# Cross attention two steps at a time, with a shared transposed tile

**Profile.** How to read it: one execution, slowest core, us unless ns; L and a number is a source line. 1 busy time by engine, 2 the same in 40 slices (tenths; PEclk the granted TensorE clock), 3 DMA queues, 4 the chain that set the end, 5 groups by cost and what they waited for, 6 DMA issues and landing times.

```text
span 242.7 us, 5239 instructions
## 1 busy us (share of the span) xinstructions
PE 231.8 (96%) x2032; PEld 197.1 (81%) x2032; DVE 131.1 (54%) x348; ACT 115.6 (48%) x262; POOL 59.1 (24%) x94
## 2 busy tenths in 40 slices
PE   7899999999999999999869989999999999999992
PEld 6799866787777777777754568899998999999991
DVE  3798656546444545446234462322447766868672
ACT  0559621343323232331224320855952878878860
POOL 2668454333444242430130001511200000000000
PEclk9999999999999999999999999999999999999998
DMA  5976000000000000009741405080027488988401
GB/s 162 330 252 223 5 4 0 3 0 3 0 3 0 4 0 3 0 11 228 290 155 31 169 5 171 11 310 29 3 86 256 151 265 286 316 294 282 148 3 47
DMA packets 20864, 27.53 MB, mean 113 GB/s; under 512 B 5464, under 2 KB 16480, under 8 KB 20832
## 3 DMA queue, kind: packets, MB, share of 16 engines
q1 hardware_dynamic: 20480, 26.88, 33.8%
q10 hardware_dynamic: 352, 0.22, 0.3%
HBM read 26.84 MB, written 0.26 MB: 112 GB/s over the span
## 4 chain that ended last, share of the span: by engine, by line
PE 87%; DVE 4%; ACT 2%; POOL 2%; issue 2%; DMA 1%; DVEq 0%; SPq 0%
PE bank L746 12%; PE bank L1119 10%; PE bank L737 9%; PE bank L1195 6%; PE bank L796 6%; PE bank L775 5%; PE bank L761 4%; PE bank L1060 3%; PE bank L1087 3%; PE bank L698 3%; PE bank L679 3%; PE bank L1067 3%; PE bank L1094 3%; PE bank L1201 3%; PE bank L969 2%; PE bank L1049 2%
## 5 line engine op out<-in xcount | busy, mean ns | idle before, releaser
L586 POOL TENSOR_SCALAR p_sb<-p_sb,rrec 128x320 f32<-128x320 f32 x30 | 32.2, 1085 | 49.8 <-DVE rrec L1663 49.8
L1330 ACT ACTIVATE p_sb<-s_sb,nmax_s 128x320 f32<-128x320 f32 x32 | 17.7, 555 | 40.4 <-DVE nmax_s L1649 40.4
L1119 PE MATMUL bank<-xg,eW 128*128 128x128 f32 x224 | 26.2, 275 | 0.0
L1119 PEld LDWEIGHTS bank<-xg,eW 128*128 128x128 f32 x224 | 25.6, 192 | 0.3 <-issue 0.3
L1678 DVE COPY v_ctx<-bank 128x512 f32<-128x512 f32 x16 | 11.1, 691 | 21.9 <-PE bank L746 21.9
L1649 DVE CUSTOM_DVE_ANT_0 s_sb<-bank,neg_mask 128x320 f32<-128x320 f32 x32 | 14.4, 488 | 10.5 <-PE bank L761 10.3
L1506 ACT ACTIVATE hT<-bank,vec_cols 128x128 f32<-128x128 f32 x56 | 18.3, 364 | 3.5 <-PE bank L1119 1.6
L1946 DVE TENSOR_TENSOR eW_low<-eW,eW_high 128x2048 fp32r<-128x2048 f32 x7 | 16.0, 2291 | 3.2 <-ACT eW_high L1512 3.2
L737 PE MATMUL bank<-xT_high,Wk_high 128*128 128x256 f32 x80 | 17.7, 302 | 0.0
L1320 ACT ACTIVATE kT<-bank 128x512 f32<-128x512 f32 x16 | 9.5, 600 | 14.8 <-PE bank L737 14.8
L775 PEld LDWEIGHTS bank<-ident,p_sb 128*128 128x128 f32 x96 | 10.3, 140 | 7.5 <-issue 7.4
(11 more groups left out here) (244 smaller groups left out, 484.2 us busy)
## 6 DMA issues: line engine op xcount, KB each, us to landing
eW<-in_L_ffn_W SPq DMA_DIRECT2D x16, 1024.0 KB, 5.5
aW<-in_L_attn_W SPq DMA_DIRECT2D x2, 1024.0 KB, 6.5
Wq<-in_L_xattn_Wq SPq DMA_DIRECT2D x2, 512.0 KB, 6.1
Wk<-in_L_xattn_Wkv SPq DMA_DIRECT2D x2, 512.0 KB, 7.4
keys<-in_ctx SPq DMA_DIRECT2D x4, 256.0 KB, 3.3
Wv<-in_L_xattn_Wkv SPq DMA_DIRECT2D x1, 1024.0 KB, 8.2
Wout<-in_L_xattn_Wout SPq DMA_DIRECT2D x1, 1024.0 KB, 8.7
aWV<-in_L_attn_W_V SPq DMA_DIRECT2D x2, 512.0 KB, 6.4
```

Of the source, the lines that this page charges most:

```text
L586: pool.tensor_scalar(here, here, rrec[:, j:j + 1], None, ALU.mult).then_inc(p_scaled, 1)
L1119: last = pe.matmul(bank[f % 4][:, 0:tokens], eW1[k][:, d, f * P:(f + 1) * P], tokens_in[:, d, :], start=(d == 0), stop=(d == DT - 1))
L1330: act.activation(p_sb[:, b % 2, j, data_cols(b)], s_sb[:, j, :], ACT.Exp, bias=nmax_s[:, j:j + 1], scale=-1.0, accum_out=rsum[:, n:n + 1]) ...
```

**Old kernel.**

| what | of the page |
|---|---|
| profiled execution, its span | 244.48 us, 242.7 us |
| TensorE matmuls busy | 231.8 us (96%) |
| VectorE, ScalarE, GpSimd busy | 131.1, 115.6, 59.1 us |
| key chunks L737, 240 matmuls | 17.7 + 16.0 + 16.1 us |
| transposes L775, 96 | 13.9 us |
| scaling on GpSimd L586, 30 | 32.2 us, 1085 ns each |
| exponentials L1330, 32 | 17.7 us, 555 ns each |
| copies of key chunks L1320, 16 | 9.5 us, 600 ns each |
| copies of transposes L1656, 30 | 15.3 us, 550 ns each |

**Reference program.**

```python
xn = layer_norm(x, g1, b1)                  # context
ln_lat = layer_norm(latents, g2, b2)
q = ln_lat @ Wq
k, v = jnp.split(jnp.concatenate([xn, ln_lat], axis=1) @ Wkv, 2, axis=-1)
...
weight = jnp.einsum('bhld,bhnd->bhln', q * scale, k * scale)
weight = jnp.where(full_mask[:, None, None, :], weight, neg)
weight = jax.nn.softmax(weight.astype(jnp.float32), axis=-1)
out = jnp.einsum('bhln,bhnd->bhld', weight, v)
return out.transpose(0, 2, 1, 3).reshape(b, l, heads * dim_head) @ Wout
```

**Patch.** Two steps make a round. In a round TensorE does both scores, then the four or five chunks of both steps, both transposes and both value products; the softmax of a round runs while its chunks are projected, and the transposes go into the banks of the scores. The probabilities of the two `j` lie side by side in 640 columns, five tiles; the middle tile holds the latents' 64 keys of both. For this, the keys of `j` = 1 begin with the latents, so a key chunk is copied in two halves of 64 partitions, and products with the shared tile take 64 rows; a copy of the latents' values with its halves swapped is made by DMA. VectorE copies two transposed tiles and ScalarE three.

```diff
+    def key_at(b, j):
+
+        return b * KEYS + j * L
+
+    def cols_of(j):
+        return slice(j * KEYS, (j + 1) * KEYS)
+
+    def tiles_of(j):
+        return slice(0, ST) if j == 0 else slice(ST, TILES)
...
     FILL = (
...
+        (("k", 0, 2), ("k", 0, 3), ("v", "lat", (0, 0)), ("v", 0, (0, 0)), ("v", 0, (1, 0))),
+        (("k", 1, 0), ("k", 1, 1), ("v", "lat", (0, 1)), ("v", 0, (0, 1)), ("v", 0, (1, 1))),
...
+        (("v", 3, (0, 1)), ("v", 3, (1, 1))),
...
+                    sp.dma_start(v_swap[0:L, pair, cols], v_lat[L:P, pair, cols]).then_inc(v_swapped[n], 16)
+                    sp.dma_start(v_swap[L:P, pair, cols], v_lat[0:L, pair, cols]).then_inc(v_swapped[n], 16)
...
                 def turn_probs(q):
...
                     for j in range(2):
                         pe.wait_ge(p_scaled, 2 * q + j + 1)
-                        wait(pe, t_evac, 2 * (q - 1) + j + 1)
-                        for k in range(3):
-                            last = pe.transpose(bank[2 + j][:, k * P:(k + 1) * P], p_sb[:, b % 2, j, k * P:(k + 1) * P], ident[:])
+                        tiles = tiles_of(j)
+                        for k in range(tiles.start, tiles.stop):
+                            at = (k - tiles.start) * P
+                            last = pe.transpose(bank[2 * (q % 2) + j][:, at:at + P], p_sb[:, q % 2, k * P:(k + 1) * P], ident[:])
                         last.then_inc(t_done, 1)
...
-                        for k in range(3):
+                        for k in range(ST + 1):
                             for j in range(2):
                                 at = hp * P + j * DH
-                                last = pe.matmul(o_bank[b % 2][j * DH:(j + 1) * DH, hp * L:(hp + 1) * L], tiles[k][:, at:at + DH],
-                                                 pT[:, q % 2, j, k, side * L:(side + 1) * L], start=(k == 0), stop=(k == 2))
+                                if k < ST:
+                                    rows, v = slice(0, P), v_ctx[:, b % 2, k, :]
+                                else:
+                                    rows, v = slice(j * L, (j + 1) * L), (v_lat, v_swap)[b % 2 ^ j][:, b // 2, :]
+                                tile = ST if k == ST else k + j * (ST + 1)
+                                last = pe.matmul(o_bank[b % 2][j * DH:(j + 1) * DH, hp * L:(hp + 1) * L], v[rows, at:at + DH],
+                                                 pT[rows, q % 2, tile, side * L:(side + 1) * L], start=(k == 0), stop=(k == ST))
...
+                for m in range(ROUNDS):
+                    scores(2 * m)
+                    scores(2 * m + 1)
+                    for _ in FILL[m]:
+                        project(n)
+                        n += 1
...
+                    if m < ROUNDS - 1:
+                        turn_probs(2 * m)
+                        turn_probs(2 * m + 1)
+                        attend(2 * m)
+                        attend(2 * m + 1)
                 pe.wait_ge(ld_wout, 16)
                 pe.wait_ge(attn_ready, 2)
-                pe.wait_ge(s_evac, 2 * STEPS)
+                pe.wait_ge(v_evac, nth("v", len(PROJ) - 1))
                 output_projection(0)
+                turn_probs(STEPS - 2)
                 turn_probs(STEPS - 1)
...
+                    for j in range(2):
+
+                        rows = slice(j * DH, (j + 1) * DH)
+                        if of == "lat":
+                            to = kT[rows, hps, :].rearrange("p h (b k) -> p h b k", b=B)[:, :, :, 0 if j else WINDOW:L if j else KEYS]
+                            ins = act.activation(to, here[rows, :].rearrange("p (h b m) -> p h b m", h=2, b=B), ACT.Copy)
+                        else:
+                            ins = act.activation(kT[rows, hps, key_at(of, j):key_at(of, j) + WINDOW],
+                                                 here[rows, :].rearrange("p (h m) -> p h m", h=2), ACT.Copy)
...
+                for m in range(ROUNDS):
+                    exponentials(2 * m)
+                    exponentials(2 * m + 1)
+                    for fill in FILL[m]:
+                        if fill[0] == "k":
+                            read_keys(n)
+                        n += 1
...
+                for m in range(ROUNDS):
+                    minima(2 * m)
+                    minima(2 * m + 1)
+                    inverse_sums(2 * m)
+                    inverse_sums(2 * m + 1)
+                    for fill in FILL[m]:
                         if fill[0] == "v":
                             read_values(n)
                         n += 1
+                    if m < ROUNDS - 1:
+                        read_turned(2 * m)
+                        read_turned(2 * m + 1)
```

More of the change, by code:

```diff
@@ L73, in perceiver_block @@
     TURN_BANK = (2, 3, 6, 7)
-    SMALL_STEP = 3
+    SMALL_ROUND = 1
+    OUT_BANK = (4, 0)
     PRO = len(PRO_BANK)
@@ L80, in perceiver_block @@
     PAIR = 2 * KEYS
-    WIDE = 3 * P
+    TILES = 2 * KEYS // P
     QUADS = HP // 2
@@ L85, in key_cols @@
     def key_cols(b):
-        return slice(b // 2 * PAIR + b % 2 * KEYS, b // 2 * PAIR + b % 2 * KEYS + KEYS)
+        return slice(b * KEYS, (b + 1) * KEYS)
     def ctx_at(b):
@@ L92, in lat_at @@
         return p * PAIR + WINDOW
-    def data_cols(b):
-        return slice(b % 2 * L, b % 2 * L + KEYS)
+    def key_at(b, j):
[4 more added lines that the diff above has]
+        return slice(0, ST) if j == 0 else slice(ST, TILES)
     PROJ = [("k", "lat", g) for g in range(QUADS)] + [("k", 0, 0), ("k", 0, 1)]
     AHEAD = len(PROJ)
+    ROUNDS = STEPS // 2
     FILL = (
[16 rows of a table removed]
[8 rows of a table added]
     )
@@ L219, in perceiver_block @@
         rsum = sb("rsum", [P, 4])
-        rrec = sb("rrec", [P, 2])
+        rrec = sb("rrec", [P, 4])
         attnT = sb("attnT", [P, HP, TOK])
@@ L274, in perceiver_block @@
                 keys = sb("keys", [P, B, ST, D])
-                kT = sb("kT", [P, HP, B // 2 * PAIR])
+                kT = sb("kT", [P, HP, B * KEYS])
                 v_ctx = sb("v_ctx", [P, 2, ST, INNER])
                 v_lat = sb("v_lat", [P, B // 2, INNER])
[L278 to L281, removed]
+                v_swap = sb("v_swap", [P, B // 2, INNER])
+                s_sb = sb("s_sb", [P, 4, KEYS])
+                p_sb = sb("p_sb", [P, 2, 2 * KEYS])
+                pT = sb("pT", [P, 2, TILES, P])
+                neg_mask = sb("neg_mask", [P, B, L + KEYS], BF16)
                 mask_u8 = sb("mask_u8", [P, B, WINDOW], U8)
-                nmax_s = sb("nmax_s", [P, 2])
+                nmax_s = sb("nmax_s", [P, 4])
             with ExitStack() as before:
@@ L379, in perceiver_block @@
         t_done, t_evac, pv_done, attn_ready = sem("t_done"), sem("t_evac"), sem("pv_done"), sem("attn_ready")
+        t_evac_odd = sem("t_evac_odd")
+        v_swapped = [sem(f"v_swapped{n}") for n in range(4)]
         full_done, full_act, full_dve, lat_tiles, xn_ready = sem("full_done"), sem("full_act"), sem("full_dve"), sem("lat_tiles"), sem("xn_ready")
@@ L456, in _ @@
                 load_outputs_weight()
+                for n, (pair, half) in enumerate(((0, 0), (0, 1), (1, 0), (1, 1))):
+                    cols = slice(half * INNER // 2, (half + 1) * INNER // 2)
+                    sp.wait_ge(v_evac, nth("v", at_proj("v", "lat", (pair, half)) + 1))
+                    sp.dma_start(v_swap[0:L, pair, cols], v_lat[L:P, pair, cols]).then_inc(v_swapped[n], 16)
+                    sp.dma_start(v_swap[L:P, pair, cols], v_lat[0:L, pair, cols]).then_inc(v_swapped[n], 16)
                 sp.wait_ge(proj_done, at_proj("k", B - 1, QUADS - 1) + 1)
@@ L560, in high_keys @@
                     pool.tensor_copy(xT_high[:, :, ctx_at(b):ctx_at(b) + WINDOW], xt[:, b % 2, :, :]).then_inc(xt_high, 1)
[L562 to L568, removed]
+                pool.memset(neg_mask[:, :, 0:L], 0.0)
+                link(pool.memset(neg_mask[:, :, KEYS:L + KEYS], 0.0))
                 for b in range(B):
@@ L574, in short_path @@
                 for b in range(B):
-                    at = b % 2 * L
-                    pool.tensor_scalar(neg_mask[:, b, at:at + WINDOW].rearrange("q (t p) -> q t p", t=ST),
+                    pool.tensor_scalar(neg_mask[:, b, L:KEYS].rearrange("q (t p) -> q t p", t=ST),
                                        mask_u8[:, b, :].rearrange("q (p t) -> q t p", t=ST), MASKED, -MASKED,
@@ L580, in short_path @@
                 high_keys(3)
-                for q in range(STEPS - 1):
+                for q in range(STEPS - 2):
                     b = q // QUADS
@@ L584, in short_path @@
                         pool.wait_ge(recip_ready, 2 * q + j + 1)
-                        here = p_sb[:, b % 2, j, data_cols(b)]
-                        pool.tensor_scalar(here, here, rrec[:, j:j + 1], None, ALU.mult).then_inc(p_scaled, 1)
+                        here = p_sb[:, q % 2, cols_of(j)]
+                        n = 2 * (q % 2) + j
```

(107 more changed lines are left out.)

**Predicted.** TensorE was taken to set the pace in the cross attention, with almost no idle time. A gain of about 6 us against losses of about 9 us gave 247.0 us, range 242.5 to 251.0; slower had 0.62.

**After the run.** Run time went up by 3.4%.

The changed kernel takes 252.5 us (median of four runs, 252.14 to 253.24) where the kernel before takes 244.42 us (median of four): ratio 1.0335, 95% interval 1.030 to 1.037. It is slower by 8.1 us. The range ended at 251.0 us, so the direction was right and the size was not.

What follows compares the result with a forecast made beforehand.

Steps and rivals of the forecast that it cites:

- The gain: TensorE in cross attention: 16 fewer transposes save about 2.1 us, half as many changes of matmul kind 4 us; about 6 us.
- The wait for the split key copies: Third chunk waits for ScalarE's two 64-partition key reads: 0.6 us in six rounds, 3.5 us; 3 us on the first round.
- The last round: VectorE scales four tiles before freeing the output projection's bank in the last round: 1 us lost.
- The copies of the transposed tiles ahead of the products: The shared tile's copies, awaited before the value products, cost about 0.15 us a round, 1.2 us.
- The products with the shared tile: TensorE's changes between 128-row and 64-row products may cost something more; no size given.
- The other side: 64-partition key reads prove short or hide behind grouped scores; only the 6 us gain and last-round waits remain: 240 us.

**Why the prediction was right in direction and wrong in size.**

The main cause of the slowdown is the layout that lets two heads share one transposed tile, by two costs of like size, 7.3 and 6.0 us, against a gain of 5.9 us. With the shared tile's products put back to 128 rows the kernel took 245.16 us instead of 252.5 us; with the key chunks copied by one instruction of 128 partitions, 246.52 us; with both, 238.62 us, which is 5.5 us under the kernel before (244.16 us beside those runs). These three kernels mix the two heads or do not fit the mask to the keys, so they show costs and are no versions to use.

- **The gain, forecast at about 6 us** from sixteen transposes fewer and half as many changes between kinds of matmuls: right. With both costs gone a round (two steps, here with four chunks of the projection) took 9.98 us where two steps took 10.72 us before, 0.74 us in each of eight rounds, 5.9 us. Its parts came out too: ten transposes took 1.39 us where twice six took 1.62 us, 1.8 us in eight rounds against 2.1 forecast, which leaves 4.1 us for the changes between kinds against 4.
- **The wait for the split key copies, forecast at 0.6 us in six rounds and 3 us on the first:** right. The third chunk of a round came 0.60 us late by the starts of TensorE's groups (the recorded wait is 0.44 us), copying whole gave 0.59 us back in a round, and the first scores started at 29.29 us instead of 26.45 us. A copy of 64 partitions took ScalarE as long as one of 128 with the same 512 elements (both 589 ns in the profiles with and without the split), so splitting doubled it.
- **The last round, forecast at 1 us:** right, a recorded wait of 1.02 us for the copy of a value chunk by VectorE ahead of the output projection.
- **The copies of the transposed tiles ahead of the products, forecast at 0.15 us in each round, 1.2 us:** the sum came out by luck. In the later rounds the products began 1.39 us after the first of ten transposes, 0.04 us more than the transposes alone take at the 0.135 us each of the kernel before. Instead there were two single waits, 0.51 us in the first round for the DMA copy of the swapped values and 0.67 us in the second for ScalarE's copies.
- **The products with the shared tile, named as "may cost something more" and left out of the sum: this is the step that failed.** They cost 7.3 us. Every step goes from 128-row to 64-row products and back twice; by the round that is six changes more than with 128 rows throughout, because the last 64-row products run into the scores, which have 64 rows as well. Each costs 0.147 us, 0.88 us in a round. When the 64-row products of a step's two pairs of heads were put side by side, four of the six were left and the kernel took 250.02 us. The kernel before already showed a price for a change of kind, about 0.1 us (the scores follow a pair of matmuls after 0.33 us, where the next pair follows after 0.24 us), and the forecast used it on the gain only; six such changes in eight rounds on the loss would have been 4.8 us and a forecast near 252 us.
- **The other side, key copies that turn out short, for 240 us:** they did not. Even with copies of 128 partitions the 64-row products alone held the kernel at 246.52 us.

The Trainium skill, page TensorEngine Tiling (Array Packing), section Key Properties, says that "Changing tiling mode (not just tile) drains the TensorE". The traces fit this: each change of the row count cost 0.147 us, where one 64-row pair followed another after 0.055 us. The drain itself stands in no row.

One thing was not forecast and is not explained. From the second output projection to the end, which the change does not touch, the traces of the changed kernel and of the four made from it are about 2 us shorter than that of the kernel before (121.28 us in the changed kernel, 123.30 us before). Most of it lies between this projection and the value projection of the self-attention, where the kernel before stands 1.84 us, put down to "issue"; that gap is in none of the five later traces. Nothing in the runs tells why. So up to there the changed kernel lost 10.8 us, and the 8.1 us of the whole time hide about 2 us of the loss; of the 5.5 us under the kernel before, about 2 us are of this kind.

**What to carry to other kernels.**

Before packing half-empty tiles, count the changes of matmul shape that the packing puts into the inner loop, and give each the price that the trace shows for a change: here two transposes of about 0.135 us a round were saved and six changes of row count, 0.147 us each, were added. Put what has the same row count side by side: the order that did this removed two of the six changes and took 2.5 us less. A stage with that row count right behind the last of them saves two more by the count, as the scores did here. And a ScalarE copy split over partitions cost its full length twice here (two of 589 ns instead of one), so look at what waits for the second half.

**What the hardware showed unexpectedly.**

- A change between 128-row and 64-row products cost TensorE 0.147 us here (0.88 us in a round for six, 0.59 us for four), with no wait recorded: it shows only in the distance between the starts of groups.
- Two 64-row products on different halves of the rows start together (64.44 and 64.45 us in the kernel that puts them side by side), and from the second pair on they follow after 0.055 us, so the pair is no slower than two products of 128 rows at 0.029 us each.
